# Another order of the same instructions on four engines, and other PSUM banks, in a two-layer decoder

## What was changed

The four lists are replaced by others with the same stages. Every PE stage also gets new bank numbers. No function, shape or instruction is changed; PE, ACT, DVE and Pool issue the same instructions in other orders. The lists in full:

```diff
@@ -46,33 +46,33 @@
 
 
 PE_ORDER = """
-load.x@0 qkv0.r0@1 qkv0.r1@2 qkv0.r2@3 qkv0.r3@4 qkv0.v0@5 s.a2@67 s.a3@01 qkv0.v3@2 qkv0.r4@3 s.a4@56 qkv0.r5@7 qkv0.v2@0 p.a2@14 s.a5@56 p.a3@31
-qkv0.v1@4 qkv0.r6@0 s.a6@56 o.a2@1 p.a4@37 s.a7@24 o.a3@5 p.a5@61 o.a4@0 p.a6@37 o.a5@2 qkv0.r7@4 p.a7@16 o.a6@5 load.c@0 tern@37 o.a7@2 ky.all@5
-s.a0@16 s.a1@40 kx.1@3 kx.0@7 kx.2@2 p.a0@51 p.a1@60 o.a0@4 o.a1@3 kx.3@7 out0.0@2 out0.1@1 tx.0@5 vx.0@0 qx.00@6 tx.1@4 qx.01@3 s.x0@72 qx.10@5
-s.x1@10 s.x2@64 vx.2@3 p.x0@27 vx.1@5 qx.11@0 p.x1@14 vx.3@6 s.x3@27 s.x4@53 o.x0@0 p.x2@14 s.x5@62 o.x1@7 p.x3@03 s.x6@51 o.x2@4 o.x3@7 p.x4@03
-s.x7@26 outx.0@4 p.x5@71 o.x4@5 p.x6@03 o.x5@2 tq.0@6 o.x6@4 quant.0@1 p.x7@75 vy.all@0 tf.0@3 o.x7@2 ffn.0@6 outx.1@4 t1.0@5 qkv1.0@7 tq.1@1 v1.0@0
-quant.1@3 tf.1@2 tlq.0@6 tlk.0@5 ffn.1@4 linkv.all@1 lin.0@0732 t1.1@5 qkv1.1@6 lout.0@4 v1.1@1 to.0@5 tp.0@0 tlk.1@2 tlq.1@3 out1.0@7 lin.1@4651
-ty.0@0 qy.0@2 lout.1@3 s.y0@70 to.1@1 s.y1@45 tp.1@6 s.y4@23 out1.1@0 p.y0@71 p.y1@64 ty.1@5 s.y5@23 qy.1@0 o.y0@1 o.y1@7 p.y4@46 s.y2@52 p.y5@30
-o.y4@1 s.y3@74 o.y5@6 s.y6@25 p.y2@10 outy.0@3 s.y7@47 p.y3@62 o.y2@5 p.y6@01 mx.0@3 o.y3@4 p.y7@72 mg.0.0@65 mg.0.1@43 o.y6@0 o.y7@1 mt.0.0@2
-mt.0.1@7 outy.1@5 md.0@6 mx.1@3 mg.1.0@42 mg.1.1@01 mt.1.0@7 mt.1.1@5 md.1@3
+load.x@1 qkv0.r0@6 qkv0.r1@4 qkv0.r2@1 qkv0.r3@6 qkv0.v2@5 qkv0.r4@3 s.a2@20 s.a3@74 qkv0.v0@5 qkv0.v1@1 s.a5@26 qkv0.r5@4 p.a2@21 qkv0.v3@5 s.a4@71
+qkv0.r6@0 load.c@6 p.a3@32 o.a2@4 o.a3@2 p.a5@61 s.a6@53 s.a7@17 o.a5@6 qkv0.r7@2 p.a4@07 ky.all@1 kx.2@4 o.a4@3 p.a6@07 s.a1@26 s.a0@05 o.a6@1 kx.3@7
+kx.1@2 p.a7@60 kx.0@3 p.a1@67 o.a7@5 p.a0@62 o.a1@7 o.a0@6 vx.0@0 tern@41 out0.0@5 out0.1@6 tx.0@5 vx.2@2 qx.00@5 tx.1@6 qx.01@4 s.x0@21 qx.11@7
+s.x1@65 s.x3@12 vx.1@4 vx.3@0 qx.10@7 p.x0@43 p.x1@52 s.x2@01 s.x6@46 o.x0@5 p.x3@20 s.x4@71 o.x1@3 o.x3@0 p.x2@47 s.x7@23 o.x2@1 p.x6@70 s.x5@25
+outx.0@3 p.x4@71 o.x6@2 o.x4@5 tq.0@1 p.x7@30 quant.0@1 p.x5@46 o.x7@3 o.x5@5 tf.0@7 ffn.0@0 outx.1@1 t1.0@3 qkv1.0@0 tq.1@4 v1.0@3 quant.1@5 vy.all@4
+tf.1@2 tlq.0@2 ffn.1@1 tlk.0@2 linkv.all@6 lin.0@3107 t1.1@4 qkv1.1@5 lout.0@7 to.0@6 v1.1@1 tp.0@3 tlq.1@6 out1.0@2 tlk.1@0 lin.1@2140 ty.0@7 qy.0@7
+s.y0@47 s.y1@35 lout.1@2 to.1@7 s.y4@56 tp.1@3 p.y0@42 out1.1@5 p.y1@42 o.y0@5 s.y5@60 ty.1@3 o.y1@1 qy.1@6 p.y4@12 s.y6@40 s.y3@57 p.y5@31 o.y4@6
+s.y2@32 o.y5@1 outy.0@1 p.y6@67 s.y7@23 o.y6@0 p.y3@61 p.y2@74 mx.0@6 o.y3@0 mg.0.0@56 mg.0.1@21 p.y7@30 mt.0.0@2 o.y2@4 o.y7@6 mt.0.1@0 outy.1@6
+md.0@3 mx.1@1 mg.1.0@52 mg.1.1@71 mt.1.0@2 mt.1.1@1 md.1@6
 """
 ACT_ORDER = """
-load.x qkv0.r0 qkv0.r1 qkv0.r2 qkv0.r3 qkv0.v0 tern s.a2 s.a3 qkv0.r4 s.a4 qkv0.r5 p.a2 qkv0.v2 p.a3 s.a5 qkv0.v3 qkv0.v1 qkv0.r6 s.a6 p.a4 p.a5 s.a7
-p.a6 qkv0.r7 p.a7 load.c s.a0 s.a1 kx.0 kx.2 p.a0 p.a1 tx.0 vx.0 qx.00 tx.1 s.x0 qx.10 s.x1 s.x2 p.x0 vx.2 p.x1 s.x3 s.x4 p.x2 p.x3 s.x5 s.x6 p.x4
-s.x7 p.x5 p.x6 tq.0 p.x7 vy.all tf.0 t1.0 tq.1 v1.0 elu.0 tf.1 tlk.0 t1.1 lout.0 elu.1 v1.1 tp.0 tlk.1 ty.0 qy.0 lout.1 s.y0 tp.1 s.y1 s.y4 p.y0 p.y1
-ty.1 qy.1 s.y5 p.y4 p.y5 s.y2 s.y3 p.y2 s.y6 p.y3 s.y7 mx.0 p.y6 p.y7 mg.0.0 mg.0.1 mt.0.0 mt.0.1 mx.1 mg.1.0 mg.1.1 mt.1.0 mt.1.1
+load.x qkv0.r0 qkv0.r1 qkv0.r2 qkv0.r3 qkv0.v2 s.a2 qkv0.r4 tern s.a3 qkv0.v0 qkv0.v1 s.a5 p.a2 qkv0.v3 qkv0.r5 load.c p.a3 s.a4 p.a5 qkv0.r6 s.a6
+qkv0.r7 p.a4 s.a7 p.a6 s.a1 s.a0 p.a7 p.a1 kx.0 p.a0 kx.2 tx.0 vx.2 qx.00 tx.1 s.x0 vx.0 s.x1 s.x3 p.x0 qx.10 p.x1 s.x2 p.x3 s.x6 s.x4 p.x2 s.x7 p.x6
+s.x5 p.x4 tq.0 p.x7 p.x5 tf.0 t1.0 tq.1 elu.0 v1.0 vy.all tf.1 tlk.0 t1.1 lout.0 elu.1 tp.0 tlk.1 v1.1 ty.0 qy.0 s.y0 lout.1 s.y1 tp.1 p.y0 s.y4 p.y1
+ty.1 qy.1 s.y5 p.y4 p.y5 s.y6 s.y3 p.y6 s.y2 p.y3 mx.0 s.y7 p.y2 mg.0.0 mg.0.1 p.y7 mt.0.0 mt.0.1 mx.1 mg.1.0 mg.1.1 mt.1.0 mt.1.1
 """
 DVE_ORDER = """
-qkv0.r0 rot.0 qkv0.r1 rot.1 qkv0.r2 rot.2 s.a2 s.a3 qkv0.r3 rot.3 n.a2 m.a2 n.a3 m.a3 s.a4 qkv0.r4 tern rot.4 s.a5 n.a4 m.a4 qkv0.r5 rot.5 n.a5 m.a5
-s.a6 o.a2 qkv0.r6 rot.6 n.a6 s.a7 m.a6 o.a3 o.a4 n.a7 m.a7 o.a5 o.a6 qkv0.r7 ternc rot.7 o.a7 ky.all s.a0 s.a1 kx.1 n.a0 m.a0 n.a1 m.a1 o.a0 o.a1 kx.3
-out0.0 nx.0 out0.1 nx.1 qx.01 s.x0 n.x0 m.x0 s.x1 s.x2 n.x1 m.x1 n.x2 vx.1 m.x2 qx.11 vx.3 s.x3 s.x4 n.x3 m.x3 o.x0 n.x4 m.x4 o.x1 s.x5 s.x6 n.x5 m.x5
-o.x2 o.x3 n.x6 m.x6 s.x7 n.x7 m.x7 outx.0 o.x4 nq.0 o.x5 o.x6 quant.0 o.x7 ffn.0 n1.0 outx.1 nq.1 qkv1.0 quant.1 f1.0 tlq.0 ffn.1 linkv.all n1.1 lin.0
-qkv1.1 to.0 f1.1 tlq.1 out1.0 ny.0 lin.1 s.y0 to.1 s.y1 s.y4 out1.1 ny.1 s.y5 o.y0 o.y1 s.y2 o.y4 s.y3 o.y5 s.y6 outy.0 s.y7 nz.0 o.y2 o.y3 mg.0.0
-mg.0.1 o.y6 o.y7 outy.1 nz.1 md.0 mz.0 mg.1.0 mg.1.1 md.1 mz.1
+qkv0.r0 rot.0 qkv0.r1 rot.1 qkv0.r2 s.a2 qkv0.r3 rot.2 s.a3 n.a2 m.a2 rot.3 s.a5 tern n.a3 m.a3 s.a4 n.a5 qkv0.r4 qkv0.r5 rot.4 m.a5 rot.5 o.a2 n.a4
+s.a6 m.a4 o.a3 o.a5 qkv0.r6 s.a7 rot.6 n.a6 m.a6 ky.all qkv0.r7 rot.7 n.a7 o.a4 s.a1 s.a0 kx.3 m.a7 n.a1 n.a0 o.a6 m.a1 m.a0 kx.1 o.a7 o.a1 o.a0
+out0.0 ternc nx.0 out0.1 nx.1 qx.01 s.x0 qx.11 n.x0 m.x0 s.x1 s.x3 vx.1 n.x1 n.x3 vx.3 m.x1 m.x3 s.x2 s.x6 n.x2 m.x2 o.x0 s.x4 n.x6 o.x1 o.x3 n.x4
+m.x6 s.x7 o.x2 n.x7 s.x5 m.x4 n.x5 m.x7 outx.0 nq.0 m.x5 o.x6 o.x4 quant.0 o.x7 o.x5 ffn.0 n1.0 outx.1 nq.1 qkv1.0 quant.1 f1.0 tlq.0 ffn.1 n1.1
+linkv.all lin.0 qkv1.1 to.0 f1.1 tlq.1 out1.0 ny.0 lin.1 s.y0 s.y1 to.1 s.y4 out1.1 ny.1 s.y5 o.y0 o.y1 s.y6 s.y3 o.y4 o.y5 s.y2 outy.0 o.y6 nz.0 s.y7
+mg.0.0 o.y3 mg.0.1 o.y2 o.y7 outy.1 nz.1 mg.1.0 md.0 mg.1.1 mz.0 md.1 mz.1
 """
 POOL_ORDER = """
-qkv0.r0 qkv0.r1 qkv0.r2 qkv0.r3 tern mask1 qkv0.r4 n.a2 n.a3 qkv0.r5 n.a4 n.a5 qkv0.r6 n.a6 n.a7 qkv0.r7 n.a0 n.a1 out0.0 xb.0 out0.1 xb.1 n.x0 n.x1
-n.x2 n.x3 n.x4 n.x5 n.x6 n.x7 outx.0 ffn.0 outx.1 ffn.1 out1.0 xby.0 out1.1 xby.1 outy.0 outy.1 md.0 md.1
+qkv0.r0 qkv0.r1 qkv0.r2 qkv0.r3 tern qkv0.r4 n.a2 n.a3 qkv0.r5 n.a5 n.a4 mask1 qkv0.r6 n.a6 qkv0.r7 n.a7 n.a1 n.a0 out0.0 out0.1 n.x0 xb.0 n.x1 n.x3
+n.x2 xb.1 n.x6 n.x4 n.x7 n.x5 outx.0 ffn.0 outx.1 ffn.1 out1.0 out1.1 xby.0 outy.0 xby.1 outy.1 md.0 md.1
 """
 TEXTS = {"pe": PE_ORDER, "act": ACT_ORDER, "dve": DVE_ORDER, "pool": POOL_ORDER}
 ATT = {"a": "att0", "x": "attx", "y": "atty"}
```

## The computation

```python
x = _layernorm(x + _L0_attn_ref(x, ...))       # 16 heads of 64, rotary, causal window
x = _layernorm(x + _L0_xattn_ref(x, ctx, ctx, ...))  # 16 heads of 64, keys/values from ctx
x = _layernorm(x + _L0_ffn_ref(x, weight))     # Hadamard, 4-bit activations, ternary weight
x = _layernorm(x + _L1_attn_ref(x, ...))       # linear attention, 16 heads of 16, elu+1
x = _layernorm(x + _L1_xattn_ref(x, ctx, ctx, masks, ...))  # 16 heads of 16, masked
x = _layernorm(x + _L1_ffn_ref(x, w1, w3, w2)) # 8 experts, 32 tokens each, silu(gate)*up
```

## Where the time went without the edit

| what | value |
|---|---|
| time, median of 3 (lowest to highest) | 216.18 us (215.19 to 217.74) |
| profiled execution: its own time, as span of its slowest core | 214.6 us |
| spans of the 8 cores in it | 209.5 to 214.6 us |
| PE busy | 186.6 us (87%) |
| PE busy in each of the 13 slices (of 40) from 54 to 123 us | 90% or more |
| DVE busy | 118.5 us (55%) |
| ACT busy | 109.5 us (51%) |
| Pool busy | 55.3 us (26%) |
| chain that ended last | PE 60%, DVE 16%, ACT 6%, DMA 5% |

### Its profile

One profiled execution on the slowest core, in us unless ns is written; L12 is line 12 of the kernel. 1 busy time (PEld: TensorE's weight loads), 2 busy tenths in 40 slices (PEclk: granted clock), 3 DMA queues, 4 the chain that ended last, 5 costly groups with the idle time before them and its releaser, 6 DMA issues.

```text
span 214.6 us, 4054 instructions; the slowest of 8 cores (209.5 to 214.6 us)
## 1 busy us (share of the span) xinstructions
PE 186.6 (87%) x1432; PEld 129.1 (60%) x1432; DVE 118.5 (55%) x368; ACT 109.5 (51%) x301; POOL 55.3 (26%) x83
## 2 busy tenths in 40 slices
PE   6799979888999999999999985875976999997780
PEld 6586645566778887767888753453734656553330
DVE  0015999875742427768955468777094584451302
ACT  2179998976390036849863123050276899111110
POOL 4024994542040223606650110102002001011001
PEclk9999999999999999999999998799799999986866
DMA  5999998982840066009300039803079800058000
GB/s 95 283 341 214 279 244 282 321 204 85 263 145 3 0 177 227 5 0 287 119 0 3 0 96 267 309 15 123 3 215 304 292 0 3 0 150 276 7 3 24
DMA packets 16484, 30.40 MB, mean 142 GB/s; under 512 B 1104, under 2 KB 11600, under 8 KB 16464
## 3 DMA queue, kind: packets, MB, share of 16 engines
q1 hardware_dynamic: 16464, 30.13, 46.9%
HBM read 29.87 MB, written 0.26 MB: 140 GB/s over the span
## 4 chain that ended last, share of the span: by engine, by line
PE 60%; DVE 16%; ACT 6%; issue 6%; DMA 5%; POOL 3%; SPq 0%; POOLq 0%; ACTq 0%; DVEq 0%
PE bank L1039 27%; PE bank L1176 6%; PE bank L1318 6%; ACT t_area L667 4%; DVE p_area L888 4%; PE bank L1138 4%; PE bank L1199 4%; DMA w_area<-in_wqkv 3%; PE bank L1159 2%; DMA w_area<-in_w 2%; PE bank L1053 2%; PE bank L1337 2%; PE bank L1149 2%; PE bank L1205 2%; PE bank L1269 1%
## 5 line engine op out<-in xcount | busy, mean ns | idle before, releaser
L593 POOL TENSOR_SCALAR p_area<-p_area,rowinv 128x128 f32<-128x128 f32 (+1 forms) x32 | 25.2, 800 | 32.9 <-DVE rowinv L900 32.9
L622 POOL TENSOR_SCALAR var_e<-mv 128x1 f32<-128x1 f32 x12 | 2.6, 220 | 99.0 <-DVE mv L816 98.9
L716 ACT ACTIVATE pt_area<-bank 128x512 f32<-128x512 f32 (+1 forms) x48 | 24.0, 566 | 6.1 <-PE bank L1176 6.0
L1039 PE MATMUL bank<-xT,w_area 128*128 128x256 f32 (+1 forms) x128 | 25.5, 355 | 1.5 <-DMA w_area<-in_wqkv 1.5
L1176 PE MATMUL bank<-ident_s,p_area 128*128 128x128 f32 x176 | 24.0, 278 | 2.3 <-issue 2.0
L1039 PEld LDWEIGHTS bank<-xT,w_area 128*128 128x128 f32 x128 | 21.4, 206 | 6.7 <-issue 2.7
L1176 PEld LDWEIGHTS bank<-ident_s,p_area 128*128 128x128 f32 x176 | 19.3, 141 | 9.1 <-issue 7.2
L667 ACT ACTIVATE t_area<-bank 32x512 f32<-32x512 f32 x32 | 18.8, 588 | 7.3 <-PE bank L1039 6.9
L638 ACT ACTIVATE xT<-bank 128x256 f32<-128x256 f32 (+1 forms) x11 | 4.4, 402 | 35.2 <-PE bank L1053 31.0
L703 ACT ACTIVATE p_area<-bank,negmax 128x256 f32<-128x256 f32 x32 | 14.7, 485 | 6.8 <-DVE negmax L878 6.8
L888 DVE CUSTOM_DVE_ANT_0 p_area<-bank,mask 128x256 f32<-128x256 f32 x32 | 11.7, 421 | 10.0 <-PE bank L1159 10.0
(11 more groups left out here) (157 smaller groups left out, 356.3 us busy)
## 6 DMA issues: line engine op xcount, KB each, us to landing
w_area<-in_w SPq DMA_DIRECT2D x9, 704.0 KB, 6.5
w_area<-in_w SPq DMA_DIRECT2D x6, 640.0 KB, 8.6
lin_area<-in_w SPq DMA_DIRECT2D x5, 704.0 KB, 10.3
w_area<-in_wqkv SPq DMA_DIRECT2D x6, 512.0 KB, 9.8
qk_area<-in_w SPq DMA_DIRECT2D x2, 704.0 KB, 10.9
w_area<-in_wout SPq DMA_DIRECT2D x1, 1024.0 KB, 16.0
w_area<-in_wk SPq DMA_DIRECT2D x1, 1024.0 KB, 16.7
w_area<-in_wv SPq DMA_DIRECT2D x1, 1024.0 KB, 17.3
```

The lines of the kernel that those rows point to most:

```text
L593: last = nc.gpsimd.tensor_scalar(p_ring[:, p, i, 0, 0:keys], p_ring[:, p, i, 0, 0:keys], rowinv[:, c, i, 0:1], None, ALU.mult)
L716: nc.scalar.activation(pt[:, slot, i, 0:cols], b[:, 0:cols], ACT.Copy).then_inc(done, 1)
L1039: last = mm(out, lhsT, rhs, start=(i == 0), stop=(i == len(pairs) - 1))
```

## Forecast, written ahead of the run

The prediction took TensorE to bound the kernel, busy 186.6 of 214.6 us, so only its 28 us of idle time and the clock could change. Terms 1.3 + 1 + 0.5 = 2.8 us, 216.18 to 213.4 us, range 209.8 to 217.0.

## Measured

New time over old: 0.9736, so faster.

The kernel went from 216.96 us (median of 4 runs, 215.19 to 218.01) to 210.83 us (median of 4, 210.42 to 210.95): ratio 0.9736, interval 0.9677 to 0.9795. That is 6.1 us by the medians, where 2.8 us were forecast. Every ratio here, and every average over executions, leaves out those in which one die of the chip ran slow, so this ratio stands for 5.7 us and not for 6.1. In the profiled executions the slowest core went from 214.6 to 209.0 us, the median core from 211.3 to 207.7 us.

What follows compares the result with a forecast made beforehand.

Steps and rivals of the forecast that it cites:

- vy.all (forecast 1.3 us): Behind quant.1, vy.all's 1.73 us of matmuls fill TensorE's 2.1 us wait; less 0.4 us new wait at ffn.0, gain 1.3 us.
- 130 to 150 us and the wait for ny.1 (forecast 1 us): From 130 to 150 us, out1.0 ahead of tlk.1 and more stages in ny.1's wait save 1 of 6.1 us idle.
- The first 40 us (forecast 0.5 us): From 30 to 40 us TensorE idles 2.1 us; the new order gives ScalarE and VectorE the same work, gain 0.5 us.
- The experts (forecast 0): p.y7 and o.y2 behind mg.0.1: weights asked for earlier, but outy.1 later and second gate product at low clock; counted 0.
- The way to slower that was named: lout.1 waits some 1.5 us, outy.1 delays mx.1 by 1 us, vy's gap lost to linkv.all: 218.5 us; slower 0.16.

## Afterwards

### Why the forecast had the direction right and the size too small

**The main cause.** The gain of 6.1 us (216.96 to 210.83 us by the medians, 5.7 us by the ratio 0.9736) comes first of all, by about 4.3 us, from TensorE's stages taken out of stretches in which it had little or no idle time and put where it was waiting. The orders up to out1.0 (the end of the linear attention, first tile) alone, in front of the old ones, gave 0.9737, as much as the whole change, but at a higher granted clock; the orders from there on alone, called the late orders below, gave 0.9884. At equal clock the traces show three places.

The first is vy.all, the projection of the fifth block's values. With vy.all alone put back in its old place the changed kernel took 212.97 us: the stretch between the ends of the second block's two output products, outx.0 and outx.1, grew from 12.6 to 14.8 us on every core, and the next, from which vy.all had been taken, stayed at 12.64 on the one core at full clock. That is 2.1 us; against the kernel before, 14.45 us there became 12.64, and 12.41 in the next became 12.64.

The second is vx.0, a projection of the second block's values, which moved ahead of out0.0, the first block's output product, into the first block: from the end of out0.1 to the end of outx.0 the time fell from 35.56 to 34.53 us, and vx.0's four matmuls are the only ones that left. This 1.0 us is read from the trace and not tested by itself.

The third lies between ty.1, the transposes of the fifth block's second tile, and the experts' first gate product. This stretch fell by 2.85 us (17.51 to 14.66), and in sum it lost s.y5, o.y0 and p.y7 (scores, product with the values, and transposes of three pairs of heads, 1.06, 0.57 and 1.02 us of matmuls). Of the 2.85 us 1.1 came back between the two gate products (12.22 us on cores that do not wait for weights there, 13.36 with the late orders; p.y7 moved there) and about 0.4 ahead of ty.1 (17.90 and 18.65 us on two cores before, 18.67 on two cores after, all at a granted clock near 0.91), while 0.4 was saved in the last stretch, where 11.02 us became 10.60 at full clock: 1.7 us net. By stretches this is 1.8 - 0.2 + 1.0 + 1.7, about 4.3 us.

A second reckoning agrees. A straight line through the spans of all cores against their granted clocks, over the executions on record, gives at 0.96 an estimate of 211.5 us for the kernel before (212.1 in a second set of its executions) and 207.4 for the changed one: 4.1 to 4.7 us at equal clock. The orders up to out1.0 alone are worth 2.9 us by it, the late orders alone 1.5, where the stretches give 2.6 and 1.7.

**vy.all (forecast 1.3 us).** The step was that its 1.73 us vanish into the 2.1 us wait for the quantized tile, less 0.4 us of new wait at ffn.0, the product behind the first such tile. The direction and the condition were right: the wait fell to 0.4 us, ffn.0 waits 0.52 us, and the stretch is 1.8 us shorter than before, of which the next gives back 0.2. Against the changed kernel with vy.all put back the move is worth 2.1 us, so the term was too small by 0.3 to 0.8 us. The condition matters more than the size: in the kernel before, the same stage moved alone saved 0.35 us in its stretch, and the kernel took 1.0064 of its time, as ScalarE's copy of vy.all there stood in front of other work and cost 1.6 us behind. In that kernel the old place of vy.all was itself a wait, for the first quantized tile (1.21 us once vy.all had gone), and the three stages p.x5, o.x7 and o.x5, which the change puts there instead, cover it.

**130 to 150 us and the wait for ny.1 (forecast 1 us).** The step was that out1.0 ahead of tlk.1 (a pair of transposes), and more stages in the wait for ny.1 (the norm that ty.1 transposes), take 1 us out of this stretch. It failed. From t1.1 to the end of out1.0 the kernel took 8.70 us and takes 8.69; from there to ty.1 it took 17.90 and 18.65 us on two cores and takes 18.67 at nearly the same clock. out1.0 ahead of tlk.1 saved nothing that shows, and the stages that fill the wait for ny.1 do not shorten that stretch. They could pay only behind ty.1, where the work is then missing, and of that the forecast said nothing. Nor was the wait there on most cores: 1.62 us on the slowest, 0 to 0.57 us on the other seven. o.y0 and s.y5 moved ahead of ty.1 alone, in the kernel before, gave 0.9988 (0.9955 to 1.002): behind ty.1 0.9 us was saved, and the part ahead of it grew to 18.90 us or more. With all the late orders that part holds the two stages too and takes 18.67. So the gain of the late part is real (0.9884 alone), but which of its moves makes it no run separates. The trace narrows it: p.y7's 1.0 us came back as 1.1, so what is left is o.y0 and s.y5, together with o.y1 between ty.1 and qy.1 (where the two moved alone left a wait of 0.57 us), and 0.4 us in the last stretch, 10.60 us at full clock with the late orders and 11.02 with the old, where VectorE's gate product now stands ahead of its down product. The order of the last pairs is a candidate too.

**The first 40 us (forecast 0.5 us).** The step was that TensorE would idle less from 30 to 40 us; it did, busy 8.74 of 10 us where it was busy 7.87. The stretch to the end of out0.1 is not shorter (73.57 and 73.87 us, not resolved) but holds vx.0's 1.9 us of matmuls as well. So the gain came as room for vx.0, 1.0 us later on, twice what was counted; that the two belong together is argued, not tested.

**The experts (forecast 0).** The step was that moving p.y7 and o.y2 behind the first gate product gains nothing net. p.y7 cost about 1.1 us ahead of the second gate product, as feared (o.y2 came too, but o.y6 of the same size left), and the weights no longer hold it up: it starts 0.56 us behind mx.1, the transposes of its input, on all cores, where before three of the eight waited 1.18 to 1.26 us. The 1.0 us that p.y7's leaving saves ahead of the first gate product was not priced, so 0 was near by two terms that cancel. Whether the low clock of the second gate product would last, I left at zero.

**The clock, which no term held.** The slowest core of the profile before needed 15.15 us from the second gate product to the last matmul, at a mean granted clock of 0.67; four cores at full clock needed 11.02. After, all eight needed 12.3 at 0.81. So the slowest core gained 2.8 us there although the work at full clock shrank by only 0.4, while the median core of the profile went down by 3.6 us and the slowest by 5.6. Over the executions on record the slowest core stood 3.7 us behind the median core before (215.1 against 211.4 us) and 1.4 us after (209.0 against 207.6): the median core gained 3.8 us, near the 4.3 of the stretches, and the slowest 2.3 more. But the slowest cores' mean granted clock was the same, 0.944 to 0.947 before and 0.944 after. If the clock gave these 2.3 us, then by where in the span it was low, and not by its mean. The profiles point to the last stretch; no run set the clock by itself, and so this stays argued, not shown.

**The way to slower that was named** (lout.1, a product of the linear attention, held up 1.5 us by the scores now ahead of it; outy.1, and with it mx.1, held up by 1 us; vy.all's gap lost to linkv.all on VectorE) did not come as a whole. Its two terms on 216.18 us give 218.7, not the 218.5 that it stated. The stretches with lout.1 and linkv.all are about 0.4 and 0.2 us longer and no more. The 1 us ahead of mx.1 did come, as the 1.1 us between the two gate products, and was paid for by what left the stretch ahead of them.

**The banks.** The forecast did not price them. With the orders of the change and the old banks from tx.0 on the kernel took 233.88 us, 23 us above the change. A TensorE stage may fill a bank only when the last user has emptied it, and the emptying engine works in its own order: qx.11, a projection of the second block's queries, put in bank 0, waited 3.27 us until ScalarE had emptied vx.0 behind four exponentials. With the homes of before the new orders lose; whether other homes than those of the change would do as well was not run. The Trainium skill, page "PSUM — Partial Sum Buffer", section "Summary: rules for kernel authors", asks for a different bank, or at least a different quadrant, while another engine reads, guarded by a semaphore per bank; the 3.27 us of this trace are what that guard cost where the bank was chosen badly.

**Luck.** That the forecast had the right sign and half the size owes something to chance: the 1 us from 130 to 150 us was not there, and the late orders, counted at 0 behind ty.1, gave 1.7 us in its place.

### What to carry to other kernels

In a kernel bound by one in-order engine, look for its waits on another engine's chain and for a stage without dependents nearby that can stand there; but check what the old place of that stage was covering, and move the pieces together: the same move was worth 2.1 us with its partners and 0.35 us in its stretch without them. Look as well at the next stage behind the filled wait (a copy that it hid may now be bare), and at the order of the emptying engine. An order and the homes of its buffers are one choice: changed apart, they cost here 23 us where the order gains 6.

### What the runs showed of the hardware

In the experts' part TensorE's clock was granted at 1.00 (2.4 GHz), 0.81 or 0.50 (1.2 GHz), and in these profiles 0.81 came to cores in neighbouring pairs. The stretch from the second gate product (mg.1.0) to the last down product (md.1), us at its mean granted clock:

| core | 0 | 1 | 2 | 3 | 4 | 5 | 6 | 7 |
|---|---|---|---|---|---|---|---|---|
| before | 15.15 at 0.67 | 13.99 at 0.74 | 11.02 at 1.00 | 11.02 at 1.00 | 11.02 at 1.00 | 11.02 at 1.00 | 12.73 at 0.81 | 12.73 at 0.81 |
| after | 12.30 at 0.81 | 12.31 at 0.81 | 12.30 at 0.81 | 12.31 at 0.81 | 12.30 at 0.81 | 12.31 at 0.81 | 12.31 at 0.81 | 12.31 at 0.81 |

The Trainium skill, page "TensorE: Matmul & The Clock Gate", section "Seeing it yourself" in Part 1, tells of a peak-current limiter that takes a whole die to 13/16 of the clock. The figure agrees with 0.81. That it takes a whole die does not agree with the profile before, where cores 0 and 1 had it and 2 and 3 of the same die did not; the measurement decides. With only the orders up to out1.0 changed no core had it, with only those behind changed cores 2, 3, 6 and 7 did.
